# The causal mask of the row-maximum pass: added by VectorE inside the maximum instead of by a matmul

## The chip, the cores and the metric

One Trainium2 chip, one core. The metric is device time in microseconds of the whole launch. TensorE does the matmuls, VectorE, ScalarE and GpSimd the rest, SyncE issues DMAs. TensorE has two clock levels, 1.2 and 2.4 GHz; the profile gives the granted clock as a share of the higher one.

## The reference

Four sequences of 768 tokens (256 image patches, tokenised, and 512 text tokens) of width 256 go through causal attention with 16 heads of 64 and then through a mixture of eight experts. What matters here is the middle:

```python
sim = jnp.einsum('bhid,bhjd->bhij', q, k) * SCALE
causal_mask = jnp.triu(jnp.ones((n, n), dtype=bool), k=1)
sim = jnp.where(causal_mask, jnp.asarray(-jnp.finfo(sim.dtype).max, sim.dtype), sim)
attn = jax.nn.softmax(sim, axis=-1)
out = jnp.einsum('bhij,bhjd->bhid', attn, v)
```

## The kernel before

**Two passes over the scores.** Heads are worked in pairs: `n` counts 32 pairs (four batches by eight), `hd` is the head in the pair. For each head a first pass computes scores with queries on the partitions, only to take each query's maximum over its allowed keys; a second pass computes the scores again, transposed (keys on the partitions), with the maximum subtracted by a 65-row matmul, and exponentiates them for the product with the values. The maxima go from VectorE (`mx`) through a transpose on TensorE (`turn_maxima`), a copy on ScalarE (`m_row`) and a DMA into `query_max` before the second pass of that head begins.

**The maximum pass.** `MAX_PIECES` cuts the lower triangle of 6 x 6 tiles of 128 into six pieces of at most 512 columns, with eight (query tile, first key, width, column of `mx`) entries in all: widths 128, 256, 384, 512, 512, 512, 128 and 256. Six of the eight end at the diagonal tile (query tiles 0, 1, 2 and 3, and the second halves of 4 and 5); the first 512 keys of query tiles 4 and 5 need no mask. On TensorE `max_piece` (L549) writes the scores of a piece into one of two PSUM banks (`mx_b[:, i % 2]`), one matmul for each entry, and where the entry has the diagonal tile a second matmul (L561) of `ident_b` with `mask_q` adds 0 or -1e30 over its 128 columns in the same accumulation. It then signals `mx_full`. On VectorE `max_piece` (L1044) waits for it, does a `tensor_reduce` with max for each entry (L1052) and signals `mx_free`, for which TensorE waits before it writes that bank two pieces later. `join_maxima` (L1058) joins the two halves of query tiles 4 and 5. The second pass has its own mask, `mask_k`, added by a matmul at L584.

**The order of the work** is written out by hand for each engine in `first_head(n)` and `second_head(n)`. TensorE mixes the maximum pass of the coming head with the score pieces of the present one, the product with the values of the one before (L605 to L609), the projections of the pair after next (L527, each piece of width 384 in three fp32r terms), value projections, and once per four pairs and more rarely the work of the neighbouring batches (tokens, norms, router). VectorE follows the same order: reductions, the low parts of projections and values (L1041, L1095: a PSUM bank less its rounded part), normalisation of outputs (L1066 to L1074), and, spread one by one between the reductions, the Newton steps for reciprocal roots (L1111 to L1119), norms (L1142 to L1176, L1217) and their moments. GpSimd computes the low part of the probabilities (L503) and splits weights.

**Constants.** GpSimd clears and fills `ident`, `ident_b`, `mask_q` and `mask_k` (128 x 128 each) at the start (L470 to L483).

Of the kernel before, what the change touches and what calls it, by code (L numbers as in the profile page):

```python
# [8 lines left out]
BF16 = mybir.dt.bfloat16  # L9
U32 = mybir.dt.uint32  # L10
ALU = mybir.AluOpType
ACT = mybir.ActivationFunctionType
AX = mybir.AxisListType
ds = bass.ds

P = 128
# [3 lines left out]
MASKED = -1e30  # L20
# [15 lines left out]
MAX_PIECES = [  # L36
    [(0, 0, 128, 0), (1, 0, 256, 1)],
    [(2, 0, 384, 2)],
    [(3, 0, 512, 3)],
    [(4, 0, 512, 4)],  # L40
    [(5, 0, 512, 5)],
    [(4, 512, 128, 6), (5, 512, 256, 7)],
]
# [19 lines left out]
def fusion_block_kernel(nc, x, txt, tok_W, tok_gamma, norm_w, Wq, Wkv, Wout, Wg, gate_w, w1, w2, out):  # L63
    B, C_IN, IMG, _ = x.shape
    _, N_TXT, D = txt.shape
    GRID = IMG // PATCH
    N_IMG = GRID * GRID
# [7 lines left out]
    PAIRS = HEADS // 2  # L75
    COUPLES = PAIRS // 2
    E, _, HID = w1.shape
    HC = HID // P
    CAP = int(2.0 * N / E)
# [33 lines left out]
    with top:  # L113
# [91 lines left out]
        with small:  # L205
# [7 lines left out]
            def sb(name, shape, dt):  # L213
                return attn.enter_context(nc.sbuf_tensor(name, shape, dt))
# [10 lines left out]
            nw = sb("nw", [P, DC], F32)  # L225
            gw = sb("gw", [P, DC, E], F32)
            ident_b = sb("ident_b", [P, P], BF16)
            mask_q = sb("mask_q", [P, P], BF16)
            mask_k = sb("mask_k", [P, P], BF16)
            img = sb("img", [P, GRID, IMG], F32)  # L230
            h_even = sb("h_even", [P, NT, D], F32)
# [6 lines left out]
            key_both = sb("key_both", [P, 2, 2, N], F16)  # L238
            key_max = sb("key_max", [P, 2, 2, N], F16)
            query_both = sb("query_both", [P, 2, 2, N], F16)  # L240
# [12 lines left out]
            mx = sb("mx", [P, 2, 8], F32)  # L253
# [13 lines left out]
            def ps(name, shape):  # L267
                return psum.enter_context(nc.psum_tensor(name, shape, F32))

            st_b = ps("st_b", [P, 2, 512])  # L270
            mx_b = ps("mx_b", [P, 2, 512])
# [103 lines left out]
            def load_image(eng, b, g, c, done):  # L375

                r = ROWS * g + PATCH * c
                src = x[b:b + 1, c].rearrange("a (g q) w -> (a q) g w", q=PATCH)
                eng.dma_start(img[r:r + PATCH, :, 0:IMG - g], src[:, :, g:IMG]).then_inc(done, 16)
# [5 lines left out]
            with nc.Block() as block:  # L385
# [73 lines left out]
                @block.gpsimd  # L459
                def _(pool):  # L460

                    stage_v = stage[:].rearrange("p (c n) -> p c n", c=DC)
                    wv_src = Wkv.rearrange("(c p) n -> p c n", p=P)
                    pool.dma_start(stage_v[:, :, HEADS:VCOLS], wv_src[:, :, INNER:2 * INNER]).then_inc(v_w_in, 16)
                    pool.dma_start(stage_v[:, :, 0:HEADS], Wg.rearrange("(c p) n -> p c n", p=P)).then_inc(v_w_in, 16)
                    for c in range(C_IN):
                        load_image(pool, 0, SHIFTS - 1, c, img_in_last)
                    pool.dma_start(wq_raw[:], Wq.rearrange("(c p) n -> p c n", p=P)).then_inc(qk_w_in, 16)
                    pool.dma_start(wk_raw[:], Wkv.rearrange("(c p) n -> p c n", p=P)[:, :, 0:INNER]).then_inc(qk_w_in, 16)
                    pool.memset(ident[:], 0.0)  # L470
                    pool.memset(ident_b[:], 0.0)
                    pool.memset(mask_q[:], 0.0)
                    pool.memset(mask_k[:], 0.0)
                    pool.memset(v_hi[:, :, :, DH:DH + 1], 1.0).then_inc(consts, 1)

                    pool.wait_ge(consts, 2)
                    for m in (ident, ident_b):
                        pool.affine_select(out=m[:], in_=m[:], compare_op=ALU.not_equal, fill=1.0, base=0,
                                           pattern=[[-1, P]], channel_multiplier=1)
                    pool.affine_select(out=mask_q[:], in_=mask_q[:], compare_op=ALU.is_ge, fill=MASKED, base=0,  # L480
                                       pattern=[[-1, P]], channel_multiplier=1)
                    pool.affine_select(out=mask_k[:], in_=mask_k[:], compare_op=ALU.is_ge, fill=MASKED, base=0,
                                       pattern=[[1, P]], channel_multiplier=-1).then_inc(consts, 1)  # L483

                    def split_pair(n):

                        u, p = n % 2, n % PAIRS
                        if n >= 2:
                            pool.wait_ge(pj_free, PJ["proj", n - 2, 3] + 1)
                        cols = slice(p * P, p * P + P)  # L490
                        for i, raw in enumerate((wq_raw, wk_raw)):
                            pool.tensor_copy(wp[u][0][:, i], raw[:, :, cols]).then_inc(pair_w, 1)
                        pool.wait_ge(pair_w, 4 * n + 2)
                        for i, raw in enumerate((wq_raw, wk_raw)):
                            pool.tensor_tensor(wp[u][1][:, i], raw[:, :, cols], wp[u][0][:, i],
                                               ALU.subtract).then_inc(pair_w, 1)

                    def low_part(n, hd, i):
                        e = 12 * n + 6 * hd + i
                        w = sum(q[2] for q in SCORE_PIECES[i])  # L500
                        at = PIECE_START[i]
                        pool.wait_ge(st_free, e + 1)
                        pool.tensor_tensor(p_lo[:, hd, at:at + w], p32[:, e % RING32, 0:w],  # L503
                                           p_hi[:, hd, at:at + w], ALU.subtract).then_inc(p_lo_done, 1)

                    pool.wait_ge(qk_w_in, 32)
                    split_pair(0)
                    split_pair(1)

                    pool.wait_ge(v_w_cut, 2)  # L510
                    pool.dma_start(stage[:, 0:PAIRS * D].rearrange("p (k n) -> p k n", k=PAIRS),
                                   Wout.rearrange("(k p) n -> p k n", p=P)).then_inc(o_w_in, 16)
                    for n in range(NP):
                        if n + 2 < NP:
                            split_pair(n + 2)
                        for hd in range(2):
                            for i in range(NPIECE):
                                low_part(n, hd, i)

                @block.tensor  # L520
                def _(pe):
# [27 lines left out]
                    def max_piece(n, hd, i):  # L549
                        e, u = 12 * n + 6 * hd + i, n % 2  # L550
                        if e >= 2:
                            pe.wait_ge(mx_free, e - 1)
                        at = 0
                        for q, k0, w, _ in MAX_PIECES[i]:
                            dst = mx_b[:, i % 2, at:at + w]
                            diag = k0 <= q * P < k0 + w
                            mm = pe.matmul(dst, query_both[:, u, hd, q * P:q * P + P],  # L557
                                           key_both[:, u, hd, k0:k0 + w], start=True, stop=not diag)
                            if diag:
                                d0 = at + q * P - k0  # L560
                                mm = pe.matmul(mx_b[:, i % 2, d0:d0 + P], ident_b[:], mask_q[:],  # L561
                                               start=False, stop=True)
                            at += w
                        mm.then_inc(mx_full, 1)

# [286 lines left out]
                    for i in range(4):  # L852
                        c, half = i // 2, i % 2
                        for t in range(TH):
                            mm = pe.transpose(four[i][:, t * P:t * P + P], xn[:, TH * half + t, c * P:c * P + P],
                                              ident[:])
                        mm.then_inc(x2t_full, 1)
                    pe.wait_ge(x2t_copied, 4)
                    for t in range(NT):
                        for c in range(DC):  # L860
                            mm = pe.matmul(o_b[:, t * E:t * E + E], x2T[:, c, t * P:t * P + P], gw[:, c, :],
                                           start=c == 0, stop=c == DC - 1)
# [172 lines left out]
                def _(dve):  # L1035
# [8 lines left out]
                    def max_piece(n, hd, i):  # L1044
                        e = 12 * n + 6 * hd + i
                        if i == 0 and n > 0:

                            dve.wait_ge(mt_full, 2 * n)
                        dve.wait_ge(mx_full, e + 1)
                        at = 0  # L1050
                        for _, _, w, col in MAX_PIECES[i]:
                            r = dve.tensor_reduce(mx[:, hd, col:col + 1], mx_b[:, i % 2, at:at + w], AX.X, ALU.max)  # L1052
                            at += w
                        r.then_inc(mx_free, 1)

# [415 lines left out]
                    scores = o_b[:, 0:NT * E].rearrange("p (t e) -> p t e", e=E)  # L1471
# [376 lines left out]
```

## Time and profile before

| | us |
|---|---|
| three runs | 1242.60, 1245.92, 1244.61 |
| median | 1244.61 |
| the profiled execution, its own time | 1244.25 |
| its span | 1242.5 |
| attention part of the span | about 66 to 840 |
| granted clock of TensorE, mean | 0.952 |

The page gives, for each engine, the busy time and its share of the span, then 40 slices of 31 us with the busy share in tenths. The first 66 us load and tokenise, 66 to 840 us are attention with the router of each batch laid in between, then come the last router and the choice of tokens, and from about 930 us the experts. A table by stretch gives busy time and number of instructions of each engine between two times. The chain of waits goes back from the last instruction, at each step to what released it, and gives each line's share of a stretch. Matmuls are pipelined and their ends are modelled, so what a matmul costs TensorE is read from the distance between starts, not from its duration.

### The profile page before, as it was taken

Reading aid. Unit: us, or ns where it says so; the run is one execution under the profiler, and the core shown is the slowest. Engines: PE = TensorE matmul, PEld = TensorE weight load, DVE = VectorE, ACT = ScalarE, POOL = GpSimd, SP = SyncE. Lnnn points to the kernel's source line nnn. Section 1 sums busy time; section 2 is a strip of 40 time slices with the busy share of each in tenths; the row PEclk is TensorE's granted clock in tenths of the full one; section 3 lists DMA queues with packets and bytes.
Section 4 is the critical chain, followed back from the end, with each engine's and each line's share of the span. In section 5 each row is a group of like instructions: output and inputs, shape, how many; then the busy total and the mean of one; then the engine's idle time right before and its main releaser. Section 6 shows DMA issues by size and latency. Waiting matters only on the chain.

```text
span 1242.5 us, 28028 instructions
## 1 busy us (share of the span) xinstructions
PE 1060.3 (85%) x10648; PEld 916.1 (74%) x10648; DVE 777.4 (63%) x1919; ACT 662.8 (53%) x1572; POOL 611.9 (49%) x659
## 2 busy tenths in 40 slices
PE   0478998899998899999899999995305999999996
PEld 0356887788787788788678878774205999999996
DVE  1546669667857766867866686664582555555551
ACT  0246665666655667656466656662203556566551
POOL 4127655666644557555466655562213354444432
PEclk9979999999999999999999999999556999999998
DMA  7223321223431114331131232110204434444422
GB/s 165 56 65 67 74 56 40 59 63 60 104 88 39 41 40 87 82 88 40 41 74 44 54 90 65 41 40 27 97 2 122 92 78 86 114 110 114 115 31 26
DMA packets 71964, 86.16 MB, mean 69 GB/s; under 512 B 16870, under 2 KB 67126, under 8 KB 71846
## 3 DMA queue, kind: packets, MB, share of 16 engines
q1 hardware_dynamic: 53040, 64.01, 20.1%
q0 software_dynamic: 10576, 17.13, 7.6%
q10 hardware_dynamic: 8230, 3.42, 1.7%
q8 instruction: 77, 1.26, 0.4%
q14 instruction: 41, 0.34, 0.1%
HBM read 33.89 MB, written 12.73 MB: 38 GB/s over the span
## 4 chain that ended last, share of the span: by engine, by line
PE 70%; DVE 19%; DMA 4%; issue 3%; ACT 2%; SPq 1%; POOL 0%; POOLq 0%; ACTq 0%; DVEq 0%
PE pj_b L527 19%; PE y_b L1613 11%; PE h_b L1613 11%; DVE mx L1052 4%; PE mx_b L557 4%; PE st_b L579 4%; PE st_b L581 4%; PE o_b L605 3%; PE o_b L609 3%; PE o_b L607 3%; DMA img<-in_x 2%; PE tr_b L620 1%; PE st_b L584 1%; PE pj_b L648 1%; DVE top_i L1793 1%
## 5 line engine op out<-in xcount | busy, mean ns | idle before, releaser
L503 POOL TENSOR_TENSOR p_lo<-p,p_hi 128x512 f16<-128x512 f32 (+1 forms) x384 | 394.7, 1040 | 327.7 <-ACT p_hi L890 324.5
L889 ACT ACTIVATE p<-st_b 128x512 f32<-128x512 f32 (+1 forms) x384 | 207.8, 541 | 143.0 <-issue 86.8
L1052 DVE TENSOR_REDUCE mx<-mx_b 128x1 f32<-128x512 f32 (+3 forms) x512 | 236.7, 500 | 49.5 <-PE mx_b L561 32.4
L890 ACT ACTIVATE p_hi<-st_b 128x512 f16<-128x512 f32 (+1 forms) x384 | 208.1, 542 | 0.0
L581 PE MATMUL st_b<-query_max,key_max 65*128 65x512 f16 (+3 forms) x512 | 154.8, 308 | 0.0
L579 PE MATMUL st_b<-query_both,key_both 128*128 128x512 f16 (+3 forms) x512 | 148.4, 309 | 4.0 <-DMA query_max<-m_row 2.8
L557 PE MATMUL mx_b<-key_both,query_both 128*128 128x512 f16 (+3 forms) x512 | 137.8, 313 | 16.2 <-DVE mx L1052 9.9
L605 PE MATMUL o_b<-v_hi,p_hi 128*128 128x65 f16 x1344 | 140.0, 195 | 3.2 <-DVE heads_out L1074 1.5
L605 PEld LDWEIGHTS o_b<-v_hi,p_hi 128*128 128x128 f16 x1344 | 123.7, 98 | 21.4 <-issue 6.5
L607 PE MATMUL o_b<-v_lo,p_hi 128*128 128x64 f16 x1344 | 139.4, 193 | 0.0
L609 PE MATMUL o_b<-v_hi,p_lo 128*128 128x65 f16 x1344 | 139.4, 194 | 0.0
L1578 POOL DMA_INDIRECT out<-ys,ids_now x48 | 76.4, 1593 | 117.7 <-DVE ys L1750 117.7
L609 PEld LDWEIGHTS o_b<-v_hi,p_lo 128*128 128x128 f16 x1344 | 123.8, 98 | 0.0
L607 PEld LDWEIGHTS o_b<-v_lo,p_hi 128*128 128x128 f16 x1344 | 123.6, 99 | 0.0
L1758 DVE TENSOR_TENSOR hT_lo<-h,hT_hi 128x384 fp32r<-128x384 f32 x128 | 71.5, 559 | 69.1 <-ACT hT_hi L1708 69.1
L1613 PE MATMUL y_b<-w_hi,hT_hi 128*128 128x256 f32 x384 | 109.7, 286 | 0.0
L1613 PE MATMUL y_b<-w_lo,hT_hi 128*128 128x256 f32 x384 | 108.6, 283 | 0.0
L1613 PE MATMUL y_b<-w_hi,hT_lo 128*128 128x256 f32 x384 | 108.6, 283 | 0.0
L527 PE MATMUL pj_b<-xT_hi,wp_hi 128*128 128x384 f32 x256 | 98.5, 385 | 1.6 <-DVE xT_lo L1186 1.3
L527 PE MATMUL pj_b<-xT_hi,wp_lo 128*128 128x384 f32 x256 | 87.4, 342 | 0.0
L527 PE MATMUL pj_b<-xT_lo,wp_hi 128*128 128x384 f32 x256 | 87.0, 340 | 0.0
L1613 PE MATMUL h_b<-gT_hi,w_hi 128*128 128x384 f32 x256 | 86.4, 338 | 0.0
(168 smaller groups left out, 2790.8 us busy)
## 6 DMA issues: line engine op xcount, KB each, us to landing
w_raw<-in_L_ffn_w SPq DMA_DIRECT2D x16, 1024.0 KB, 6.6
query_both<-cut_q_hi SPq DMA_DIRECT2D x128, 96.0 KB, 2.2
query_max<-cut_q_lo SPq DMA_DIRECT2D x64, 96.0 KB, 2.2
key_both<-cut_k_hi SPq DMA_DIRECT2D x64, 96.0 KB, 2.2
key_both<-cut_k_lo SPq DMA_DIRECT2D x64, 96.0 KB, 2.2
key_max<-cut_k_hi SPq DMA_DIRECT2D x64, 96.0 KB, 2.2
ffn_rows<-xn SPq DMA_DIRECT2D x4, 768.0 KB, 4.1
out<-h_even SPq DMA_DIRECT2D x2, 768.0 KB, 3.9
```

The costliest lines, as they stand in the source:

```text
L503: pool.tensor_tensor(p_lo[:, hd, at:at + w], p32[:, e % RING32, 0:w], p_hi[:, hd, at:at + w], ALU.subtract).then_inc(p_lo_done, 1)
L527: mm = pe.matmul(dst, lhs[a], rhs[c], start=first and i == 0, stop=last and i == 2)
L557: mm = pe.matmul(dst, query_both[:, u, hd, q * P:q * P + P], key_both[:, u, hd, k0:k0 + w], start=True, stop=not diag)
L579: pe.matmul(dst, key_both[:, u, hd, ks], query_both[:, u, hd, q0:q0 + w], start=True, stop=False)
L581: mm = pe.matmul(dst, key_max[0:65, u, hd, ks], query_max[0:65, u, hd, q0:q0 + w], start=False, stop=not diag)
L605: pe.matmul(o_v[:, q, 0:DH + 1], p_hi[:, hd, ps_], v_hi[:, j, head, :], start=first, stop=False)
L607: pe.matmul(o_v[:, q, 0:DH], p_hi[:, hd, ps_], v_lo[:, j, head, :], start=False, stop=False)
L609: mm = pe.matmul(o_v[:, q, 0:DH + 1], p_lo[:, hd, ps_], v_hi[:, j, head, :], start=False, stop=last)
L889: act.activation(p32[:, e % RING32, 0:w], st_b[:, i % 2, 0:w], ACT.Exp, scale=SCALE)
L890: act.activation(p_hi[:, hd, at:at + w], st_b[:, i % 2, 0:w], ACT.Exp, scale=SCALE).then_inc(st_free, 1)
L1052: r = dve.tensor_reduce(mx[:, hd, col:col + 1], mx_b[:, i % 2, at:at + w], AX.X, ALU.max)
L1613: mm = pe.matmul(dst, lhs[a], rhs[c], start=first and i == 0, stop=last and i == 2)
```

## The change

The matmul that adds the mask is dropped from TensorE's `max_piece`. `mask_q` becomes 512 columns wide, zero but for its last 128, which hold the triangle. VectorE's `max_piece` uses, for the six entries that end at the diagonal, one `tensor_tensor_reduce`: it adds the last `w` columns of `mask_q` to the scores, writes the sums back in place to the PSUM bank and gives their maximum, started from -1e30, to the column of `mx`. The two entries without a diagonal keep `tensor_reduce`. Waits and signals stay in their places: `mx_full` now comes with the last score matmul, `mx_free` with the last reduction.

```diff
-            mask_q = sb("mask_q", [P, P], BF16)
+            mask_q = sb("mask_q", [P, 512], BF16)
...
-                    pool.affine_select(out=mask_q[:], in_=mask_q[:], compare_op=ALU.is_ge, fill=MASKED, base=0,
+                    pool.affine_select(out=mask_q[:, 512 - P:512], in_=mask_q[:, 512 - P:512], compare_op=ALU.is_ge, fill=MASKED, base=0,
                                        pattern=[[-1, P]], channel_multiplier=1)
...
                         for q, k0, w, _ in MAX_PIECES[i]:
-                            dst = mx_b[:, i % 2, at:at + w]
-                            diag = k0 <= q * P < k0 + w
-                            mm = pe.matmul(dst, query_both[:, u, hd, q * P:q * P + P],
-                                           key_both[:, u, hd, k0:k0 + w], start=True, stop=not diag)
-                            if diag:
-                                d0 = at + q * P - k0
-                                mm = pe.matmul(mx_b[:, i % 2, d0:d0 + P], ident_b[:], mask_q[:],
-                                               start=False, stop=True)
+                            mm = pe.matmul(mx_b[:, i % 2, at:at + w], query_both[:, u, hd, q * P:q * P + P],
+                                           key_both[:, u, hd, k0:k0 + w], start=True, stop=True)
                             at += w
                         mm.then_inc(mx_full, 1)
...
-                        for _, _, w, col in MAX_PIECES[i]:
-                            r = dve.tensor_reduce(mx[:, hd, col:col + 1], mx_b[:, i % 2, at:at + w], AX.X, ALU.max)
+                        for q, k0, w, col in MAX_PIECES[i]:
+                            scores = mx_b[:, i % 2, at:at + w]
+                            if k0 + w == q * P + P:
+
+                                r = dve.tensor_tensor_reduce(scores, scores, mask_q[:, 512 - w:512], 1.0, MASKED,
+                                                             ALU.add, ALU.max, mx[:, hd, col:col + 1])
+                            else:
+                                r = dve.tensor_reduce(mx[:, hd, col:col + 1], scores, AX.X, ALU.max)
                             at += w
                         r.then_inc(mx_free, 1)
```

## Rows read from the trace of the kernel before

**Rows 1.** The page: busy time of each engine, and slices of 31 us.
```profile
PE 1060.3 (85%) x10648; PEld 916.1 (74%) x10648; DVE 777.4 (63%) x1919; ACT 662.8 (53%) x1572; POOL 611.9 (49%) x659
...
PE   0478998899998899999899999995305999999996
...
PEclk9979999999999999999999999999556999999998
```
**Rows 2.** Table by stretch: busy us (instructions) of each engine.
```profile
core 0: us, PE busy (x) PEld busy (x) DVE busy (x) ACT busy (x) POOL busy (x), PEclk, DMA share, GB/s
...
230.00:310.00 80.00, 79.22 (x950) 65.84 (x949) 53.78 (x128) 53.51 (x129) 50.40 (x55) 1.00 0.27 55
310.00:330.00 20.00, 18.31 (x220) 14.25 (x218) 18.30 (x53) 12.24 (x29) 11.19 (x15) 1.00 0.47 114
330.00:380.00 50.00, 49.13 (x532) 41.63 (x530) 30.10 (x78) 27.69 (x66) 26.53 (x30) 0.97 0.31 76
380.00:430.00 50.00, 44.31 (x468) 34.45 (x466) 41.98 (x110) 28.64 (x65) 26.46 (x30) 0.97 0.20 46
```
**Rows 3.** Chain of waits, 66 to 840 us, shares by line.
```profile
by line: PE pj_b L527 29.8%; DVE mx L1052 7.1%; PE mx_b L557 7.0%; PE st_b L579 6.6%; PE st_b L581 6.4%; PE o_b L605 4.3%; PE o_b L609 4.1%; PE o_b L607 4.0%; issue 3.5%; PE tr_b L620 2.0%; PE st_b L584 2.0%; PE mx_b L561 1.9%; DVE mx L1058
```
**Rows 4.** Chain of waits, 230 to 310 us.
```profile
by line: PE pj_b L527 40.3%; PE mx_b L557 10.4%; PE st_b L579 9.8%; PE st_b L581 9.6%; PE o_b L605 6.0%; PE o_b L609 5.7%; PE o_b L607 5.6%; PE tr_b L620 3.3%; PE mx_b L561 2.9%; PE st_b L584 2.9%; DVE xT_lo L1186 1.3%; PE tr_b L568 1.0%; D
```
**Rows 5.** Chain of waits, 380 to 430 us.
```profile
by line: DVE mx L1052 22.0%; PE pj_b L527 11.5%; issue 7.3%; DVE rt L1117 4.6%; ACT p_hi L890 4.6%; DVE xn L1176 4.2%; DVE stats L1155 3.9%; DVE aT_lo L1080 3.8%; DVE h_even L1142 3.2%; DVE rt L1115 3.2%; DVE cut_q_lo L1041 2.8%; DVE rt L11
```
**Rows 6.** Waits of TensorE and its weight load, 66 to 840 us: total, times, longest.
```profile
PE mx_b L557 <- DVE mx L1052: 9.9, 16, 2.9
...
PEld mx_b L557 <- DVE mx L1052: 20.7, 37, 3.3
```
**Rows 7.** Instructions in order of time on TensorE: start us, duration us.
```profile
484.18 0.22 PE L557 MATMUL mx_b<-key_both,query_both 128*128 128x128 f16 x1
484.23 0.22 PE L561 MATMUL mx_b<-mask_q,ident_b 128*128 128x128 bf16 x1
484.29 0.27 PE L557 MATMUL mx_b<-key_both,query_both 128*128 128x256 f16 x1
```
**Rows 8.** Groups of VectorE instructions by shape: busy us, mean ns | idle before.
```profile
L1052 DVE TENSOR_REDUCE mx<-mx_b 128x1 f32<-128x512 f32 x192 | 127.9, 684 | 29.6 <-PE mx_b L561 15.6 <-PE mx_b L557 12.2
...
L1052 DVE TENSOR_REDUCE mx<-mx_b 128x1 f32<-128x256 f32 x128 | 52.9, 414 | 0.0
...
L1052 DVE TENSOR_REDUCE mx<-mx_b 128x1 f32<-128x128 f32 x128 | 36.5, 286 | 19.8 <-PE mx_b L561 16.8
...
L1052 DVE TENSOR_REDUCE mx<-mx_b 128x1 f32<-128x384 f32 x64 | 35.1, 548 | 0.0
```
**Rows 9.** The same view: two-input and small operations.
```profile
L1041 DVE TENSOR_TENSOR cut_q_lo<-pj_b,cut_q_hi 128x384 f16<-128x384 f32 x64 | 35.3, 551 | 19.4 <-ACT cut_q_hi L876 19.4
...
L1089 DVE TENSOR_TENSOR h_even<-h_even,pj_b 128x512 f32<-128x512 f32 x24 | 16.5, 688 | 18.6 <-PE pj_b L527 18.2
...
L1068 DVE RECIPROCAL den<-den 128x6 f32<-128x6 f32 x64 | 12.2, 191 | 2.2
...
L1162 DVE BATCH_NORM_AGGREGATE mv<-stats 128x2 f32<-128x6 f32 x24 | 2.0, 155 | 0.0
```
**Rows 10.** One line's instructions: duration ns min/median/max, first and last start.
```profile
L1041 DVE TENSOR_TENSOR cut_q_lo<-pj_b,cut_q_hi x64: 539/549/559, 54.1 to 810.7; 128x384 f16<-128x384 f32 x64
...
L1115 DVE TENSOR_TENSOR rt<-rt x36: 145/166/1019, 35.5 to 866.9; 128x6 f32<-128x6 f32 x24, 128x2 f32<-128x2 f32 x12
```
**Rows 11.** Instructions in order of time on VectorE: start us, duration us.
```profile
399.01 0.50 DVE L1162 BATCH_NORM_AGGREGATE mv<-stats 128x2 f32<-128x6 f32 x6
...
400.16 0.16 DVE L1111 TENSOR_SCALAR rt<-rt 128x6 uint32<-128x6 uint32 x1
400.23 0.55 DVE L1052 TENSOR_REDUCE mx<-mx_b 128x1 f32<-128x384 f32 x1
400.70 0.16 DVE L1113 TENSOR_SCALAR rt<-rt 128x6 uint32<-128x6 uint32 x1
```
**Rows 12.** Instructions in order of time on GpSimd, 0 to 40 us.
```profile
7.72 0.26 POOL L472 MEMSET mask_q<- 128x128 bf16 x1
...
26.76 0.40 POOL L492 CAST wp_hi<-wq_raw 128x256 fp32r<-128x256 f32 x1 [16.90 <-DMA wk_raw<-in_L_attn_Wkv]
```

## The prediction

> **What bounds the kernel now.** I read the busy shares first: TensorE 85%, VectorE 63%, and over the attention part (66 to 840 us) the slices show TensorE at 8 or 9 tenths at full granted clock [rows 1]. A share is a mean over stretches with different limits, so the table by stretch came next. It shows two kinds of stretch that repeat with each of the four batches, every 200 us. In 230 to 310 us TensorE is busy 79.22 of 80 us and VectorE 53.78: TensorE is the limit and VectorE has a third of its time free. In 310 to 330 and 380 to 430 us VectorE is busy 18.30 of 20 and 41.98 of 50 us and TensorE stops now and then [rows 2]: there VectorE also does the norms and Newton steps of the next and the last batch, in program order between the reductions. The chain of waits confirms the split. In 230 to 310 us it names hardly anything but TensorE, the mask matmul L561 with 2.9% [rows 4]; in 380 to 430 us its largest entry is the reduction L1052 with 22.0% [rows 5]. Over 66 to 840 us the chain gives L1052 7.1% and L561 1.9% [rows 3]. TensorE's waits for a score bank that VectorE has not yet reduced come to 9.9 us, and its weight load shows 20.7 us for the same reason (the two overlap and are not to be added) [rows 6]. So the change takes work from the engine that is the limit in about two thirds of the part and gives work to the one that is the limit in the rest. Nothing outside 66 to 840 us is touched.
>
> **Removed: 384 mask matmuls.** 64 heads with six diagonal pieces each. The modelled 0.22 us of one is its latency; what TensorE loses is the distance to the next start: 484.23 to 484.29 us, 0.06 us [rows 7]. All 384 are 384 x 0.058 = 22 us at most. What lies on the path is what the chain says: 1.9% of 774 us = 14.7 us [rows 3]. In a TensorE stretch the check is 2.9% of 80 us = 2.3 us for the 38 or so masks of 3.2 head pairs, 0.06 us each [rows 4], the whole cost of them. Where VectorE is ahead and waits for the mask's end, the same 0.06 us comes off, and it is in that share. The weight loads that go with the masks run beside other matmuls and bring nothing more. Saved: 14.7 us.
>
> **Changed: 384 of 512 reductions.** Per head the widths with a mask are 128, 256, 384, 512, 128 and 256 columns; two of 512 stay plain reductions. First the streaming: a reduction from PSUM takes 286, 414, 548 and 684 ns for 128 to 512 columns [rows 8], and a two-input operation on a PSUM and an SBUF source 551 ns at 384 and 688 ns at 512 [rows 9]. The second input therefore costs 0 to 4 ns; I take nothing. The mask lies in SBUF, and a VectorE operation with both inputs in SBUF can be stopped by GpSimd: L1115, two or six columns, reaches 1019 ns. With one input in PSUM that does not occur: L1041 stays within 539 to 559 ns over 64 instances while GpSimd is half busy [rows 10]. The new operation has the form of L1041, so I charge no stop. The Trainium skill (SBUF — State Buffer, Who interferes with whom) says that contention with GpSimd needs two SBUF inputs or a two-port mode; by that rule the sum stays as it is.
>
> **The unknown cost: two outputs.** The new operation writes a wide output (in place, to PSUM) and a [128,1] maximum, and no row of the trace has an operation with two outputs, nor one of VectorE that writes PSUM. Call the extra time per operation d. From below: d = 0, if the narrow output leaves with the wide one; a gain is excluded, since the same columns are streamed and the reduction already costs no more than an elementwise operation. From above: a further small instruction that has to wait until the wide one has wholly drained. The longest kind in the attention part with little data is the reciprocal, 191 ns; a norm aggregate has 155 ns [rows 9]. Between them lies a further small instruction that flows in the queue: six aggregates of 155 ns fill 0.50 us, so each takes 0.07 us, and the Newton step at 400.16 us is followed by a reduction at 400.23 us [rows 11]. I take the row that is nearest to "a narrow result moved out behind a stream", 0.07 us, and add 0.01 for the wide output: d = 0.08 us. The Trainium skill (VectorE: DVE Perf Modes, Two Vector instructions with no wait between them) speaks against this change: an operation that also writes out its accumulator is two instructions, the main one and an accumulator read. No row here shows such a read; by that rule d could not be 0, and with one small instruction of 0.07 us the sum would be -14.7 + 126.6 x 0.07 = -5.8 us, or more with a slower one.
>
> **How much of d lies on the path.** The chain has L1052 with 7.1% of 774 = 55 us [rows 3]. A reduction holds VectorE for its row less about 0.08 us, because the next starts early (0.55 us at 400.23, next start 400.70) [rows 11]; the mean row of 500 ns gives 0.42 us, so 55 / 0.42 = 131 reductions lie on the path, and three in four carry a mask: 98. In 380 to 430 us the same working gives 11.0 / 0.42 = 26 of 32, so in VectorE's stretches nearly all of them count already. 98 x 0.08 = 7.8 us lost. The other 286 add 286 x 0.08 = 22.9 us to VectorE in its free time. In 230 to 310 us that is 38 x 0.08 = 3 us on 26 free us: the cover holds. But at the edges of VectorE's stretches the backlog grows and TensorE reaches them sooner; I let one tenth of it come out: 2.3 us. With d = 0.2 I would let a fifth out. Behind each longer operation on VectorE's queue stand the next reduction, the low parts of the projections (which free the pj_b banks) and the normalisation, and TensorE waits for all of them; that is what the tenth stands for. The signal that frees the bank comes d later and the one that fills it 0.06 us earlier, which about cancels for TensorE's next use of the bank.
>
> **The rest.** The mask grows to 512 columns: GpSimd's clearing of it at 7.72 us gets three more such pieces, at most 3 x 0.26 us, and its next work waits until 26.76 us for weights [rows 12]: free, and 0.8 us if that cover were gone. No queue is moved past another and no DMA changes.
>
> **Sum.** -14.7 + 7.8 + 2.3 = -4.6 us, in general -14.7 + 126.6 d: zero at d = 0.116 us, -4 us at 0.085, +4 us at 0.148. The profiled execution took 1244.25 us (span 1242.5 and 1.75 around it), the median of the runs is 1244.61, 0.03% away. 1244.6 - 4.6 = 1240.0 us. A measurement of this kernel can tell about 0.3%, 3.7 us, from no change, so the forecast is a small gain close to what can be seen.
>
> **Rivals.**
> - *The wide and the narrow output cost nothing more (d below 0.05).* For it: reduction and elementwise rows are equal to 4 ns. Against it: two outputs of different shape. Time: 1244.6 - 14.7 = 1230 us, to 1236 at 0.05.
> - *Gain and loss cancel (d 0.09 to 0.15).* The small instruction cannot start 0.08 us before the end of the wide one, as others do. Against it: every pair of neighbours with no wait in the trace overlaps. Time 1241 to 1249 us.
> - *VectorE becomes the limit (d above 0.15).* Place: 310 to 330 and 380 to 430 us and their repeats, where VectorE is at 84 to 91% already. Price at d = 0.19, the reciprocal's row: 98 x 0.19 + 286 x 0.19 / 5 = 18.6 + 10.9 = 29.5, less 14.7: +15 us, 1259 us. It decides from d = 0.15 on.
> - *Streaming at half rate*, because the new operation reads and writes the same PSUM bank. A column costs (684 - 286) / 384 = 1.04 ns [rows 8]; a second one over the mean 277 columns adds 0.29 us, d = 0.37: 98 x 0.37 + 286 x 0.37 / 10 - 14.7 = +32 us, 1277 us. Nothing in the trace shows VectorE writing PSUM, for or against.
>
> **Chances.** Forecast (d 0.05 to 0.09) 0.35, of which 0.26 is visible as a gain; no extra cost 0.17; cancelling 0.23; VectorE the limit 0.18; half rate 0.07. Faster by over 0.3%: 0.43; within: 0.32; slower: 0.25. The range leaves out half rate and the last few per cent on both sides: 1231 to 1257 us. The cases that are faster and those that are not hold about the same, so the forecast's own range stands beside it: 1236 to 1242 us.
>
> **What will show it.** Right: the 384 operations' main rows at 0.28, 0.42, 0.55 and 0.69 us, and 0.07 us more from the start of one to the start of what follows it; TensorE's busy time in 230 to 310 us less by 0.7 us per head pair, and those stretches shorter; 380 to 430 us longer by under 1 us or not at all. Wrong: main rows near twice as long (half rate), or an extra row of 0.15 us with no overlap; more of TensorE's waits for L1052, above 15 us for the matmul where it is 9.9 now; or a TensorE stretch that is not shorter although the masks are gone, which would mean that VectorE's free time there was not free.

## The result and the profile after

| | kernel before | changed kernel |
|---|---|---|
| median of the runs, us | 1244.32 (1242.6 to 1245.92, 4 runs) | 1229.26 (1225.9 to 1233.39, 4 runs) |
| profiled execution, us | 1244.25 | 1233.39 |
| its span, us | 1242.5 | 1231.6 |

The ratio is 0.987, with an interval of 0.984 to 0.990: 15 us faster, or 1.3%. A second set of runs (`again`, below) gave 0.989 (0.986 to 0.992). The forecast was a gain of 4.6 us, and its range ended at 1231 us.

The page of the changed kernel, busy times and slices, as in [rows 1]:

```profile
PE 1049.3 (85%) x10264; PEld 902.7 (73%) x10264; DVE 789.8 (64%) x2303; ACT 662.6 (54%) x1572; POOL 611.7 (50%) x659
...
PE   1488998999998899999899999995206999999996
...
PEclk9689999999999999999999999998557999999999
```

TensorE lost 384 instructions and VectorE gained 384: each new operation is two rows. These are their groups by shape, with the columns of [rows 8]:

```profile
L1049 DVE CUSTOM_DVE_ANT_0 mx_b<-mx_b,mask_q 128x256 f32<-128x256 f32 x128 | 59.4, 464 | 0.0
L1049 DVE DVE_READ_ACCUMULATOR2_ANT mx<- 128x1 f32 x384 | 54.0, 141 | 0.0
L1049 DVE CUSTOM_DVE_ANT_0 mx_b<-mx_b,mask_q 128x512 f32<-128x512 f32 x64 | 44.4, 693 | 8.5 <-PE mx_b L555 8.3
...
L1049 DVE CUSTOM_DVE_ANT_0 mx_b<-mx_b,mask_q 128x384 f32<-128x384 f32 x64 | 37.9, 592 | 0.0
L1049 DVE CUSTOM_DVE_ANT_0 mx_b<-mx_b,mask_q 128x128 f32<-128x128 f32 x128 | 37.5, 293 | 14.9 <-PE mx_b L555 14.9
```

Against the 286, 414, 548 and 684 ns of [rows 8] the main rows are 7, 50, 44 and 9 ns longer, and a read of 141 ns has come on top. The read weighs less than its row. VectorE of the changed kernel in order of time (start us, duration us):

```profile
401.51 0.28 DVE L1049 CUSTOM_DVE_ANT_0 mx_b<-mx_b,mask_q 128x128 f32<-128x128 f32 x1
401.72 0.13 DVE L1049 DVE_READ_ACCUMULATOR2_ANT mx<- 128x1 f32 x1
401.72 0.46 DVE L1049 CUSTOM_DVE_ANT_0 mx_b<-mx_b,mask_q 128x256 f32<-128x256 f32 x1
402.10 0.14 DVE L1049 DVE_READ_ACCUMULATOR2_ANT mx<- 128x1 f32 x1
402.10 0.15 DVE L1119 SCALAR_TENSOR_TENSOR rt<-rt 128x6 f32<-128x6 f32 x1
```

The read starts 0.07 us before its main row ends, as neighbours in [rows 11] do, and **the operation behind it starts at the same instant as the read**. So the queue is held only by the main row. The signal for TensorE hangs on the read, though, which ends at 401.85 us where the main row ends at 401.79: 0.06 us later.

The stretches, with the columns of [rows 2]:

```profile
core 0: us, PE busy (x) PEld busy (x) DVE busy (x) ACT busy (x) POOL busy (x), PEclk, DMA share, GB/s
...
230.00:310.00 80.00, 79.46 (x922) 65.43 (x920) 56.13 (x179) 53.23 (x128) 51.37 (x58) 0.99 0.28 61
310.00:330.00 20.00, 17.97 (x195) 14.10 (x193) 18.85 (x60) 13.17 (x32) 10.90 (x11) 1.00 0.38 92
...
380.00:430.00 50.00, 42.83 (x456) 33.18 (x455) 42.29 (x124) 26.96 (x64) 26.34 (x30) 0.93 0.21 49
```

and TensorE's waits for a score bank (total us, times, longest), which answer to [rows 6]:

```profile
PE mx_b L555 <- DVE mx L1049: 8.1, 10, 3.2
...
PE mx_b L555 <- DVE mx L1052: 2.7, 8, 0.5
```

TensorE is still the limit from 230 to 310 us, VectorE still has 24 us free there, and the waits for the bank are 10.8 us where they were 9.9. The chain of waits of the changed kernel, 66 to 830 us, answers to [rows 3]:

```profile
by line: PE pj_b L527 30.6%; PE mx_b L555 6.8%; PE st_b L573 6.6%; PE st_b L575 6.3%; DVE mx_b L1049 5.1%; PE o_b L599 4.6%; PE o_b L603 4.3%; PE o_b L601 4.3%; issue 3.5%; DVE mx L1052 2.7%; PE tr_b L614 2.2%; PE st_b L578 1.9%; PE pj_b L6
```

The reductions (L1049 and L1052) have 7.8% of 764 us in it, 60 us, where they had 55: some 5 us more of VectorE on the path. Work is further on at equal times, so the stretches are not the same pieces of work; the distance between two batches is. The six operations of the norm of a batch (L1217) mark it. Chain of waits of the kernel before and then of the changed one, 500 to 730 us:

```profile
523.05 2.99 DVE xn L1217 x6
...
723.43 2.99 DVE xn L1217 x6
```
```profile
516.83 2.99 DVE xn L1217 x6
...
714.36 2.99 DVE xn L1217 x6
```

200.4 us a batch became 197.5 in these two profiles.

Single executions of one kernel differ: 20 of the kernel before lay between 1240.62 and 1249.43 us, with a standard deviation of 2.2 us, which is as much as some terms of the sum. I therefore use two measures below: the medians of several runs with their interval, and in each profile the time from TensorE's first matmul to the last norm (867.50 - 28.26 = 839.2 us in the kernel before, 857.32 - 26.93 = 830.4 us after), called the middle. It leaves out the arrival of the image and the expert part. In these two profiles 8.9 of the 10.9 us between the spans lie in the middle.

### The profile page after: what moved, and what is told of

It is laid out like the page before. It is cut to its first block, busy times and chain, and to the rows that moved or that the text cites. A ratio compares the mean times of both kernels' runs of the same rounds, so it can differ in the third digit from the quotient of the medians.

```text
span 1231.6 us, 27644 instructions
## 1 busy us (share of the span) xinstructions
PE 1049.3 (85%) x10264; PEld 902.7 (73%) x10264; DVE 789.8 (64%) x2303; ACT 662.6 (54%) x1572; POOL 611.7 (50%) x659
## 4 chain that ended last, share of the span: by engine, by line
PE 70%; DVE 19%; DMA 4%; issue 3%; ACT 2%; POOL 1%; SPq 1%; POOLq 0%; ACTq 0%; DVEq 0%
PE pj_b L527 20%; PE y_b L1613 11%; PE h_b L1613 11%; PE mx_b L555 4%; PE st_b L573 4%; PE st_b L575 4%; DVE mx_b L1049 3%; PE o_b L599 3%; PE o_b L603 3%; PE o_b L601 3%; DMA img<-in_x 2%; DVE mx L1052 2%; PE tr_b L614 2%; PE st_b L578 1%; DVE top_i L1793 1%
## 5 line engine op out<-in xcount | busy, mean ns | idle before, releaser
L1049 DVE CUSTOM_DVE_ANT_0 mx_b<-mx_b,mask_q 128x128 f32<-128x128 f32 (+3 forms) x384 | 164.1, 467 | 23.3 <-PE mx_b L555 23.2
L599 PE MATMUL o_b<-v_hi,p_hi 128*128 128x65 f16 x1344 | 142.5, 197 | 3.3 <-DVE heads_out L1074 1.7
L555 PE MATMUL mx_b<-key_both,query_both 128*128 128x512 f16 (+3 forms) x512 | 127.5, 316 | 18.2 <-DVE mx L1049 8.6
L601 PE MATMUL o_b<-v_lo,p_hi 128*128 128x64 f16 x1344 | 141.9, 195 | 0.0
L603 PE MATMUL o_b<-v_hi,p_lo 128*128 128x65 f16 x1344 | 141.9, 196 | 0.0
L1052 DVE TENSOR_REDUCE mx<-mx_b 128x1 f32<-128x512 f32 x128 | 86.4, 684 | 13.6 <-PE mx_b L555 12.4
```

Source lines behind the costliest of these rows:

```text
L555: mm = pe.matmul(mx_b[:, i % 2, at:at + w], query_both[:, u, hd, q * P:q * P + P], key_both[:, u, hd, k0:k0 + w], start=True, stop=True)
L599: pe.matmul(o_v[:, q, 0:DH + 1], p_hi[:, hd, ps_], v_hi[:, j, head, :], start=first, stop=False)
L601: pe.matmul(o_v[:, q, 0:DH], p_hi[:, hd, ps_], v_lo[:, j, head, :], start=False, stop=False)
L603: mm = pe.matmul(o_v[:, q, 0:DH + 1], p_lo[:, hd, ps_], v_hi[:, j, head, :], start=False, stop=last)
L1049: r = dve.tensor_tensor_reduce(scores, scores, mask_q[:, 512 - w:512], 1.0, MASKED, ALU.add, ALU.max, mx[:, hd, col:col + 1])
```

## The experiments

**The changed kernel again.** No edit.

> The changed kernel once more, for a closer ratio and a second profile. First theory (the mechanism was as forecast, only the operation's extra time is about 0.03 us and not 0.08, because the profile after shows 293, 464, 592 and 693 ns and a read of the accumulator beside which the next operation already runs): -14.7 + 126.6 x 0.03 = -10.9 us, ratio 0.991. Rival (something besides the masks came off, since the medians differ by 15 us): ratio 0.988 or below.

Measured 1230.3 us against 1245.27, ratio 0.9888 (0.9859 to 0.9916), 14 us; middle 826.7 us. Together with the first result the gain is 14 to 15 us. The first theory's -10.9 us lies within the second interval (-17.5 to -10.5 us) but outside the first (-19.5 to -12.4). The second interval holds the rival's 0.988 as well, so this run does not decide between them.

**TensorE's part alone.** The mask is left out of the maximum pass and the exponentials' argument is divided by 1024.

```diff
-            mm = pe.matmul(dst, query_both[...], key_both[...], start=True, stop=not diag)
-            if diag:
-                mm = pe.matmul(mx_b[:, i % 2, d0:d0 + P], ident_b[:], mask_q[:], start=False, stop=True)
+            mm = pe.matmul(dst, query_both[...], key_both[...], start=True, stop=True)
```

> TensorE's part alone: the kernel before without its 384 mask matmuls in the maximum pass and with plain reductions on VectorE. The mask is left out of the maximum pass, and the exponentials take their argument divided by 1024, so that their sums stay above zero; the second pass keeps its mask. If the chain's share of the masks is what they cost, -14.7 us (ratio 0.988). If TensorE loses more with them than the chain shows (all 384 x 0.058), -22 us (0.982). If VectorE's stretches hide part of it, -8 us or less (0.994).

1229.04 against 1245.27 us, ratio 0.9864 (0.9838 to 0.9891): -17 us, interval -20 to -14; middle 827.7 us. (This kernel leaves the mask out of the maxima alone; the work of the engines is otherwise that of the kernel before.) The chain's share of 14.7 us [rows 3] is inside, near its small end; the whole cost of 22 us is outside, and so is -8.

**VectorE's part alone.** The new operation, with the mask matmul kept.

```diff
+                            if diag:
+                                d0 = at + q * P - k0
+                                mm = pe.matmul(mx_b[:, i % 2, d0:d0 + P], ident_b[:], mask_q[:, 512 - P:512],
+                                               start=False, stop=True)
```

> VectorE's part alone: the new operation on VectorE, with the mask matmuls kept on TensorE (the mask is added twice). First theory: 98 x 0.03 + 2.3 = +4 us against the kernel before (1.003). Rival A (VectorE's longer rows are wholly covered): 0 to +1 us. Rival B (the accumulator's read holds VectorE for its own row of 0.14 us): 98 x 0.14 = +14 us (1.011).

1249.83 against 1245.27 us, ratio 1.0040 (1.0021 to 1.0058): +5 us, interval 2.6 to 7.2; middle 843.9 us. Rival B falls by a wide margin: the read does not hold VectorE for its row. Full cover falls too, by the runs; the first theory's +4 us is inside. The parts give -17 + 5 = -12 us, with an uncertainty of about 4 us from the two intervals, against -14 to -15 measured together. That agrees within the uncertainty; it does not show that the two parts are all there is.

**VectorE's time by itself, three doses.** Ahead of each masked reduction in the kernel before stands one more operation, first a clearing of one column:

```diff
+                            if k0 + w == q * P + P:
+                                dve.memset(spare[:, col:col + 1], 0.0)
                             r = dve.tensor_reduce(mx[:, hd, col:col + 1], mx_b[:, i % 2, at:at + w], AX.X, ALU.max)
```

> The price of VectorE's time by itself: the kernel before with one more clearing of a [128,1] column ahead of each of the 384 masked reductions. By the working of the prediction a small instruction takes 0.07 us of the queue and 98 of 384 lie on the path, a tenth of the rest comes out: 126.6 x 0.07 = +8.9 us (1.007). Rival (VectorE's time is worth less, as TensorE waits elsewhere): under +3 us. Rival (it is worth more, all 384 count): +27 us (1.022).

Ratio 1.0018 (1.0004 to 1.0032), +2.2 us; middle 845.7 us. The dose was not what I took it for. VectorE of that kernel in order of time:

```profile
412.20 0.42 DVE L1055 TENSOR_REDUCE mx<-mx_b 128x1 f32<-128x256 f32 x1
412.23 0.06 DVE L1054 MEMSET spare<- 128x1 f32 x1
412.55 0.55 DVE L1055 TENSOR_REDUCE mx<-mx_b 128x1 f32<-128x384 f32 x1
```

The clearing that belongs ahead of the 384-column reduction starts 0.03 us into the 256-column one and is over long before its end; it adds about 0.02 us (412.55 - 412.20 = 0.35 us from start to start, 0.33 in the kernel before). For 0.02 us the prediction's 126.6 gives 2.5 us, so this dose agrees. The next two use a reduction from PSUM instead, of 1 and of 128 columns:

```diff
-                                dve.memset(spare[:, col:col + 1], 0.0)
+                                dve.tensor_reduce(spare[:, col:col + 1], mx_b[:, i % 2, at:at + 1], AX.X, ALU.max)
```

> VectorE's time priced with an operation that does hold the queue: the kernel before with a reduction of one column ahead of each masked reduction (0.07 us of queue each, 27 us in all). The clearing of a column, tried before, started beside the reduction in front and cost only 0.02 us of queue, so its +2.2 us fits 126.6 x 0.02 = +2.5. Theory (the share of VectorE's time that lies on the path was right): 126.6 x 0.07 = +8.9 us, ratio 1.007. Rival (the share was too high as well): +3 us or less, 1.002.

> The same with a reduction of 128 columns, 0.2 us of queue each, 77 us in all: the size at which the prediction saw VectorE become the limit. By 98 of 384 on the path and a fifth of the rest: 98 x 0.2 + 57 x 0.2... = 19.6 + 11.4 = +31 us (1.025). Rival (cover holds, only those on the path count): +20 us (1.016). Rival (VectorE becomes the limit over most of the part): +45 us or more.

```profile
235.37 0.15 DVE L1054 TENSOR_REDUCE spare<-mx_b 128x1 f32<-128x1 f32 x1
235.44 0.41 DVE L1055 TENSOR_REDUCE mx<-mx_b 128x1 f32<-128x256 f32 x1
```

This one does hold the queue for 0.07 us (235.37 to 235.44). It cost 1.0032 (1.0015 to 1.0048), +4.0 us, middle 847.5 us. The 128-column one, 0.20 us each, cost 1.0245 (1.0221 to 1.0270): +30.5 us, middle 873.1 us; both of its rivals, +20 and +45 us, are outside. At 0.02 us the runs give 2.2 / 0.02 = 110 us per us of d, at 0.07 us 4.0 / 0.07 = 57, at 0.2 us 30.5 / 0.2 = 152. The prediction's formula has 126.6 and, for 0.2, 31 / 0.2 = 155. It agrees with the first and the third dose and is twice too dear at the second, where its 8.9 us is outside the runs' interval of 1.9 to 6.0. In the middle of the profiles the second dose cost 847.5 - 840.8 = 6.7 us and the first 845.7 - 840.8 = 4.9 us (840.8 is the mean of three profiles of the kernel before, below). The profiled execution of the second took 1251.2 us, 2.0 above the median of its runs, so 6.7 is rather too high. Why this dose cost less than its share stays open.

**One mask matmul, priced from the other side.** Each is done twice.

```diff
+                                pe.matmul(mx_b[:, i % 2, d0:d0 + P], ident_b[:], mask_q[:], start=False, stop=False)
                                 mm = pe.matmul(mx_b[:, i % 2, d0:d0 + P], ident_b[:], mask_q[:], start=False, stop=True)
```

> The kernel before with each mask matmul of the maximum pass done twice (the mask is added twice), to price one of them from the other side. Chain's share: +14.7 us (1.012). If taking them away gained more than the share, as -17 us says, because TensorE's stretches count them whole and VectorE's a part: +17 us (1.014). Whole cost: +22 us (1.018).

TensorE of that kernel, start us and duration us:

```profile
240.64 0.22 PE L561 MATMUL mx_b<-mask_q,ident_b 128*128 128x128 bf16 x1
240.70 0.22 PE L563 MATMUL mx_b<-mask_q,ident_b 128*128 128x128 bf16 x1
240.75 0.27 PE L557 MATMUL mx_b<-key_both,query_both 128*128 128x256 f16 x1
```

1.0071 (1.0044 to 1.0097), +8.8 us, interval 5.5 to 12; middle 849.9 us, 9.1 above the mean. All three expectations were too high, although the second matmul takes the same 0.055 us of TensorE. Adding brought +9 and taking away -17 us by the runs, or +9.1 and 827.7 - 840.8 = -13.1 us by the middles. A longest path alone would give at least as much for adding as for taking away, so part of the difference is spread of the runs or something that no run here separates; it stays open. TensorE's clock does not explain it: from 66 to 840 us the mean granted clock was 0.98 in `no_mask` and 0.99 in `double_mask`, which makes the gain by the middle too small if anything. 14.7 us stands between the two.

**The kernel before, two more profiles.** No edit.

> The kernel before, unchanged, for a second profile: from the first matmul of the tokens to the last norm (L1217, six operations) the first profile had 839.2 us, the changed kernel 830.4 and 826.7 us (-8.9 and -12.6). If the -10.8 us of the profiles is the whole of it, this one stays within 2 us of 839; if the first profile of before fell short and the medians' -14 us is all in the attention part, it reads 841 to 843 us.

> A third profile of the same kernel, for the spread: as before_two, within 2 us of 839 or at 841 to 843 us.

Middles 841.4 and 841.7 us: the first profile had been the short one. The mean of three is 840.8, that of the changed kernel's two 828.5, so the attention part gave 12.3 us and not the 8.9 that the first two profiles show. The distance between two batches, 200.4 us in the first profile, is 201.35 us in both of these, and 195.4 us in `again`. The rest of 14 to 15 us is within the spread: span less middle, which holds neither the mask matmuls nor the reductions, lies between 399.6 us (`no_mask`) and 403.3 us (the first profile of before). Two sources of the spread can be seen. One is the router's DMA, the last wait ahead of the choice of tokens, which took 3.19 us in the first profile of before and 1.81 us in `again`, with the same code:

```profile
884.01 3.19 DMA router<-router_probs
```
```profile
870.77 1.81 DMA router<-router_probs
```

The other is TensorE's clock. The changed kernel's first profile and then `again`, same code, 260 to 460 us, with the columns of [rows 2]:

```profile
260.00:460.00 200.00, 189.39 (x2076) 153.68 (x2075) 150.17 (x470) 123.99 (x291) 115.45 (x129) 0.97 0.28 65
```
```profile
260.00:460.00 200.00, 188.69 (x2111) 153.96 (x2110) 151.79 (x475) 126.79 (x298) 118.79 (x131) 1.00 0.28 65
```

From 460 to 660 us it is 0.97 and 1.00 again, and the middles are 830.4 and 826.7 us. Of the six runs of `again` the two with the lowest mean clock (0.937 and 0.938) took 1234.47 and 1233.45 us and the two with the highest (0.944 and 0.945) 1229.31 and 1225.54. The clock is not what made the changed kernel faster: its mean over these six runs is 0.941, and 0.942 over the 20 runs of the kernel before that stand against them.

**Why the main rows are longer at 256 and 384 columns.** The clearing again, ahead of each new operation of the changed kernel:

```diff
+                                dve.memset(spare[:, col:col + 1], 0.0)
                                 r = dve.tensor_tensor_reduce(scores, scores, mask_q[:, 512 - w:512], 1.0, MASKED,
```

> The changed kernel with a clearing of a [128,1] column ahead of each new operation, so that no new operation directly follows the accumulator's read. In the trace a new operation right behind a read takes 0.47 and 0.60 us at 256 and 384 columns, one with something between 0.56 us at 384. Theory (the new operation is held by the read in front of it, 0.04 us each in 182 cases): rows of 0.42 to 0.43 and 0.56 us, and against the changed kernel -2 us to no change, since the clearing takes 0.02 us itself. Rival (the widths have that time of their own): rows stay at 0.47 and 0.60 us and the kernel is 2 us slower than the changed one.

```profile
L1050 DVE CUSTOM_DVE_ANT_0 mx_b<-mx_b,mask_q 128x256 f32<-128x256 f32 x128 | 58.5, 457 | 0.0
...
L1050 DVE CUSTOM_DVE_ANT_0 mx_b<-mx_b,mask_q 128x384 f32<-128x384 f32 x64 | 37.4, 584 | 0.0
```

Ratio 0.9877 (0.9834 to 0.9919), the same as the changed kernel. The rows became shorter by 8 ns only, but the run cannot tell: the clearing runs beside the new operation, as it did above, and does not part it from the read. What speaks for the theory is in the changed kernel's own trace. The 384-column operation that starts together with a read takes 0.60 us, and the one that has something between takes 0.56 (54 and 9 instances, medians); one of each:

```profile
394.77 0.56 DVE L1049 CUSTOM_DVE_ANT_0 mx_b<-mx_b,mask_q 128x384 f32<-128x384 f32 x1
...
407.40 0.60 DVE L1049 CUSTOM_DVE_ANT_0 mx_b<-mx_b,mask_q 128x384 f32<-128x384 f32 x1
```

**One step further.** The last two operations start from the maximum of the first half, and the joining operation goes.

```diff
+                            if i == NPIECE - 1:
+                                if at == 0:
+                                    dve.wait_ge(mx_free, e)
+                                col -= 2
+                                start = mx[:, hd, col:col + 1]
...
-                                r = dve.tensor_tensor_reduce(scores, scores, mask_q[:, 512 - w:512], 1.0, MASKED,
+                                r = dve.tensor_tensor_reduce(scores, scores, mask_q[:, 512 - w:512], 1.0, start,
...
-                        dve.tensor_tensor(mx[:, hd, 4:6], mx[:, hd, 4:6], mx[:, hd, 6:8], ALU.max).then_inc(max_ready, 1)
...
-                        pe.wait_ge(max_ready, 2 * n + hd + 1)
+                        pe.wait_ge(mx_free, 12 * n + 6 * hd + 6)
```

> A further step on the changed kernel: the two operations of the last piece start from the maximum of the first half, as a per-partition operand, and write it back to the same column, so that the operation that joined the halves goes (64 of them, mean 0.3 us, up to 1.1 us where GpSimd is in its way, 8 to 10 us of TensorE's waits). TensorE waits for the last reduction itself. Theory: -5 us against the changed kernel, ratio to before 0.985. Rival (the operand costs 0.06 us in each of 128 operations and the new wait on the piece before holds VectorE): no change or slightly slower, 0.989 to 0.991.

1224.13 us against 1244.73, ratio 0.9827 (0.9802 to 0.9852), 20.6 us below the kernel before and some 6 us below the changed one (1230.3 and 1229.26); middle 822.6 us, 5.9 below the mean of the changed kernel's two. The theory's -5 us holds, and the rival's 0.989 to 0.991 lies outside the interval. The operand costs about what the rival said at 128 columns, 0.36 us against 0.29, and 0.02 us at 256:

```profile
236.04 0.36 DVE L1055 CUSTOM_DVE_ANT_0 mx_b<-mx_b,mask_q,mx 128x128 f32<-128x128 f32 x1
236.32 0.14 DVE L1055 DVE_READ_ACCUMULATOR2_ANT mx<- 128x1 f32 x1
236.32 0.49 DVE L1055 CUSTOM_DVE_ANT_0 mx_b<-mx_b,mask_q,mx 128x256 f32<-128x256 f32 x1
```

It is outweighed by the operation that is gone, which in the changed kernel still had rows of 0.24 us on the mean:

```profile
L1058 DVE TENSOR_TENSOR mx<-mx 128x2 f32<-128x2 f32 x64 | 15.6, 244 | 1.0
```

TensorE's waits ahead of the transpose of the maxima went from 10.5 us for the joining operation to 7.0 us for the last reduction.

This is the fastest version that was run.

## Why the prediction was wrong, step by step

- **The limit of each stretch**: right. TensorE from 230 to 310 us and VectorE from 380 to 430 us, before and after.
- **Saved, 14.7 us**: the size is inside the measured -17 (-20 to -14), near the low end. The fault was to let it into the range as if it were exact. The text itself had 22 us as an upper bound, and neither the general formula nor the range's low end used it.
- **Streaming costs nothing more**: right for 128 and 512 columns (7 and 9 ns), off by 50 ns at 256 and 44 ns at 384. In-place writing to PSUM is not the cause and half rate is out: 693 ns at 512 columns.
- **No stop by GpSimd**: right. The rows stay between 281 and 700 ns over 381 instances of four widths, where L1115 reaches 1019 ns [rows 10].
- **The unknown cost d = 0.08 us, which holds VectorE's queue**: this is the step that failed, in size and in kind. The queue is held 0.028 us longer on the mean ((128 x 7 + 128 x 50 + 64 x 44 + 64 x 9) / 384 ns, the extra main rows), since the following operation starts with the read. From the start of a reduction to the start of what follows it without a wait, the two traces differ by 8, 51, 42 and 14 ns at 128, 256, 384 and 512 columns, 0.029 us on the mean. What is late by about 0.09 us (0.028 and the read's 0.06) is only the signal. The Trainium skill's rule (VectorE: DVE Perf Modes, Two Vector instructions with no wait between them), that an operation which also writes out its accumulator is two instructions, is borne out by the trace, 384 reads of 141 ns; what I made of it, a cost of one small instruction or more on the queue, is not.
- **How much of it lies on the path, 7.8 + 2.3 us**: twice what was measured, and d explains it. The new operation alone cost 5 us (2.6 to 7.2; 3.1 by the middle). The same share of the queue, 126.6, gives 126.6 x 0.028 = 3.5 us with the measured d, which is inside. That share agreed with the added operations of 0.02 us (2.5 by it, 2.2 measured) and, with a fifth in place of a tenth, of 0.2 us (31 and 30.5). It failed at 0.07 us (8.9 and 4.0, or 6.7 by the middle), so it is neither confirmed nor refuted as a rule for small steps.
- **The rest** (the larger mask, no DMA moved): right. No work of GpSimd stands in the chain before 66 us.
- **The sum**: -14.7 + 10.1 = -4.6 us. With the measured d alone it is -14.7 + 3.5 = -11.2 us, 1233.4 us, well inside the stated range. With both parts as they were measured it is -17 + 5 = -12 us, and -14 to -15 us was measured; what the last 2 to 3 us are stays open, and the intervals allow for them.
- **The first rival**, "the wide and the narrow output cost nothing more" (d below 0.05), is what came, at a chance of 0.17: d is 0.028. That its 1230 us met the time to 1 us is partly luck. It stands for d = 0, and the cost that it leaves out must have been made up by a saving above 14.7 us (17 as measured alone) or by spread. The read exists but fits beside the next operation.
- **The range**: its low end was placed 1 us above the rival that it should have taken in with its own spread.

## What to carry to other kernels

An operation added to an engine's queue is priced by what it does to the start of the one behind it and to the time of its signal, and these two can differ: measure both before a row is counted. The share of a chain of waits is a first estimate of what an added instruction costs: here it met three of four added amounts and was twice too high in one, so a range has to allow for that factor. Where a sum is a difference of two terms of like size, the range has to take the bounds of both.

## What the runs showed of the hardware

- A read of the accumulator has a row of 141 ns but the operation behind it starts at the same time (401.72 us), so the main row of the mask's addition with a maximum is 7 to 9 ns longer than that of the plain reduction at 128 and 512 columns, and 44 to 50 ns at the two widths that nearly always start together with a read. That the read is the cause is not shown; it rests on 9 instances against 54.
- A clearing of one column (59 ns) starts 0.03 us into the reduction in front of it and runs beside it; a reduction of one column does not, and takes 0.07 us of the queue.
- VectorE's operation that writes its result in place to the PSUM bank that it reads took 693 ns at 512 columns, against 688 for one that reads PSUM and writes SBUF [rows 9].
- With a per-partition operand for the start value the new operation takes 0.36 us at 128 columns, against 0.29 with a constant.
